# Seeding the score banks from ScalarE: an attention kernel with its maxima moved

## The chip, the cores and the metric

The kernel runs on the 8 cores of one Trainium2 chip, each core with its own 256 of the 2048 rows of x. The metric is the device time in microseconds of the slowest core. A profile of one execution was taken on the slowest of its cores.

## The reference

```python
x = L0_attn_x                                    # (1, 2048, 128), 16 heads of 64
xn = layernorm(x)
q, k, v = heads(xn @ w_qkv.T)
fenc = fourier @ w_fproj.T + b_fproj
q = q * cos + rotate_half(q) * sin + fenc
k = k * cos + rotate_half(k) * sin + fenc
attn = softmax(einsum('bhid,bhjd->bhij', q, k) * 64 ** -0.5)
out = heads_back(einsum('bhij,bhjd->bhid', attn, v)) @ w_out.T + b_out
# moe: 8 experts: router, top 2, capacity, silu hidden layer, down weights
x = x + out + moe(xn)
```

## The kernel before

Each core computes the attention of its 256 queries over all 2048 keys. Heads go in 8 pairs (64 rows of the array each), and a pair takes 8 turns of 256 keys, 64 turns in all: turn t belongs to pair t // 8. S.t stands for the event ("S", t), the scores of a turn.

- `scores(t)` (L428) fills the two PSUM banks of `scores_at`: for each of two blocks of 128 keys and each of two heads four products of 256 columns, high keys with high queries, high keys with low queries, low keys with high queries, and `share` with `mq`. `share` is 1/64 everywhere and `mq` holds minus the largest score of each query in each of a head's 64 rows, so the last product subtracts the maximum. The products of two heads use different halves of the array's rows.
- `exps(t)` (L635) on ScalarE takes Exp of 1024 columns of `scores_at` into one of four `probs` slots. The banks are single: S.(t+1) waits for Exp(t).
- `values(t)` (L454, event O) multiplies `probs` by `v` into `oT`, 16 products for the two turns of an even turn's event list. GpSimd adds up the `probs` for the denominators (`add_up`), VectorE does some of the last pair's.
- The maxima of the next pair, events `mx`, go through the ring of three PSUM banks: TensorE makes a 128x512 product (high keys and queries, chunk c of the keys, query block i, head h), VectorE reduces it into `mparts` (L904). After the last of 16 a reduction gives `mneg` (L909), minus the maxima. Event `me`: ScalarE copies `mneg` widened into `mwide` (L719). Event `mq`: TensorE transposes it by products with the identity, ScalarE copies the result to `mq` (L726).
- The keys of the next pair, chunk by chunk: `kk` three products into a `k_bank`, then on VectorE a product with the swapped sines (L871, a DMA turns it), with the cosines (L872), the sum with `fenc` (L877); `kf` adds the turned part (L884) and ScalarE casts to `kh` (L700); `kl` takes the rest on VectorE (L890). The next chunk but one waits for it.
- `qp`, `qs`, `qh`, `ql` make the queries of a coming pair, `v` the values of a coming group of two pairs (three products each, ScalarE copies out, L732 and L734), `den` and `pj` the denominators and the projection of the pair before, `fe` the encoding.

Every engine walks through one list, EVENTS, and takes its part of each event in that order. `make_plan()` writes it: START by hand, then for each turn t three parts, `rows` (S, mx, pj), `cols` (O, oc, fold, den, me) and `full` (the rest), in the order in which they were added, with the sorts at its end. Two rules of order matter here. The ring: an `mx` with h = 0 waits until the second event before it in the ring has been read, since it takes its own place and the next one's at once. And ScalarE and TensorE are in order: whatever waits holds up all that stands behind it. Three turns of one pair as the list had them before:

```
29: S.29 mx.4.2.1.0 mx.4.2.1.1 kf.4.3 qp.5 qs.5 kk.5.0 v.2.2
30: S.30 mx.4.3.0.0 mx.4.3.0.1 O.28 O.29 kl.4.3 wn.6 qh.5
31: mx.4.3.1.0 mx.4.3.1.1 S.31 me.4 kf.5.0 ql.5 kk.5.1 mq.4 v.2.3
```

Of the kernel before, what the change touches and what calls it, by code (L numbers as in the profile page):

```python
# [13 lines left out]
P = 128  # L14
# [3 lines left out]
DH = 64  # L18
# [56 lines left out]
def mx_events(p, c, i):  # L75
# [8 lines left out]
    ("wh", 1), *mx_events(0, 2, 0), ("ql", 0), ("rk", 0, 3), ("kk", 0, 3), ("vl",), ("f3", 3), *mx_events(0, 1, 1), ("wl", 1),  # L84
    ("kf", 0, 3), *mx_events(0, 2, 1), ("kn", 0, 2), *mx_events(0, 3, 0), ("gx",), ("kn", 0, 3), *mx_events(0, 3, 1), ("me", 0),
    ("kk", 1, 0), ("v", 0, 1), ("qp", 1), ("mq", 0), ("v", 0, 0),
# [13 lines left out]
WEIGHTS_AT, NEXT_WEIGHTS_AT = -13, -10  # L100
MAX_AT = ((-8, 0, 0), (-7, 0, 1), (-6, 1, 0), (-5, 1, 1), (-4, 2, 0), (-3, 2, 1), (-2, 3, 0), (-1, 3, 1))
FIRST_MAX_AT = ((-7, 0, 0), (-6, 0, 1), (-5, 1, 0), (-5, 1, 1), (-4, 2, 0), (-3, 2, 1), (-2, 3, 0), (-1, 3, 1))
MAX_TURNED_AT = -1
# [8 lines left out]
def make_plan():  # L112
# [15 lines left out]
    for p in range(PAIRS):  # L128
        b = TURNS * p
        last = p == PAIRS - 1  # L130
        at(cols, b + TURNS, "oc", p)
        if last:
            at(full, ALL - 1, "fold", p)
            at(cols, ALL, "dn")
            at(cols, ALL, "den", p)
        else:
            at(cols, b + TURNS, "fold", p)
            at(cols, b + DEN_AT, "den", p)
        at(full, b + WEIGHTS_AT, "wh", p)
        at(full, b + WEIGHTS_AT, "wl", p)  # L140
        if p >= 2:
            at(full, b + NEXT_WEIGHTS_AT - TURNS if p > 2 else 0, "wn", p)
        for s, c, i in FIRST_MAX_AT if p == 1 else MAX_AT:
            for ev in mx_events(p, c, i):
                at(rows, b + s, *ev)
        for h in range(2):
            at(rows, b + (TURNS + 2 if last else PROJ_AT), "pj", p, h)
    for c in range(CHUNKS):
        at(full, FENC_AT[c], "fe", c)
# [6 lines left out]
    for p in range(1, PAIRS):  # L156
        b = TURNS * p
        for c in range(CHUNKS):
            at(full, b + (KEYS_AT, FIRST_KEYS_AT)[p == 1][c], "kk", p, c)
    for p in range(1, PAIRS):  # L160
        at(cols, TURNS * p + MAX_TURNED_AT, "me", p)
        at(full, TURNS * p + MAX_TURNED_AT, "mq", p)
    for g in range(PAIRS // GROUP):
# [8 lines left out]
    for t in sorted({*rows, *cols, *full}):  # L172
        assert t >= 0
        if t % TURNS == TURNS - 1 and t < ALL:

            rows[t].sort(key=lambda ev: ev[0] != "mx")

        rows.get(t, []).sort(key=lambda ev: ev[0] != "pj")
        plan[t] = rows.get(t, []) + cols.get(t, []) + full.get(t, [])
# [23 lines left out]
def block_kernel(nc, x_in, w_in, wv_in, wf_in, wo_in, bo_in, wg_in, wd_in, cos_in, sin_in, swapped_in, four_in,  # L203
                 ident_in, tri_in, earlier_in, out):
    with ExitStack() as ctx:
# [18 lines left out]

        mq = [sb(f"mq{s}", [P, OWN], F32R) for s in range(2)]
        share, minus = sb("share", [P, 2 * P], F32R), sb("minus", [P, P], F32R)
# [14 lines left out]
        mparts, mneg = sb("mparts", [P, 2 * OWN_BLOCKS, CHUNKS]), sb("mneg", [P, 2 * OWN_BLOCKS])  # L241

        mwide = sb("mwide", [P, OWN_BLOCKS, P])
        inverse = sb("inverse", [P, OWN_BLOCKS, 2])
# [44 lines left out]
        q_turned, q_summed, q_high_done, q_low_done = sem("q_turned"), sem("q_summed"), sem("q_high_done"), sem("q_low_done")  # L289
        mneg_ready, mwide_ready = sem("mneg_ready"), sem("mwide_ready")  # L290
        scores_done, exp_done, values_done, summed = sem("scores_done"), sem("exp_done"), sem("values_done"), sem("summed")
# [121 lines left out]
        def _(pe):  # L413
# [14 lines left out]
            def scores(t):  # L428
                p, n = divmod(t, TURNS)
                s, sq = p % 2, p % QSETS  # L430
                if n == 0:
                    pe.wait_ge(q_low_done, p + 1)
                    wait_read(pe, ("mq", p))
                if t == 0:
                    for c in (2, 3):
                        wait_read(pe, ("xt", c))
                if n % 2 == 0:
                    wait_low(pe, CHUNKS * p + n // 2)
                if t:
                    pe.wait_ge(exp_done, t)  # L440
                for j in range(TURN):
                    at = slice(P * (TURN * n + j), P * (TURN * n + j + 1))
                    to = [scores_at[:, h, OWN * j:OWN * (j + 1)] for h in range(2)]
                    for h in range(2):
                        mm(to[h], kh[s][ROWS[h], at], qh[sq][ROWS[h], :], stop=False)
                    for h in range(2):
                        mm(to[h], kh[s][ROWS[h], at], ql[sq][ROWS[h], :], start=False, stop=False)
                    for h in range(2):
                        mm(to[h], kl[s][ROWS[h], at], qh[sq][ROWS[h], :], start=False, stop=False)
                    for h in range(2):  # L450
                        last = mm(to[h], share[ROWS[h], 0:P], mq[s][ROWS[h], :], start=False)
                last.then_inc(scores_done, 1)
# [27 lines left out]
            def fill(ev):  # L480
# [61 lines left out]
                elif kind == "mq":  # L542
                    pe.wait_ge(mwide_ready, ev[1] + 1)
                    for i_q in range(OWN_BLOCKS):
                        last = mm(to[:, P * i_q:P * (i_q + 1)], mwide[:, i_q, :], ident[:, :])
                elif kind == "ct":
# [84 lines left out]
        def _(act):  # L631
            act.wait_ge(first_set, 1)
            act.activation(first[:, 1:2], first[:, 0:1], ACT.Sqrt)

            def exps(t):  # L635
                act.wait_ge(scores_done, t + 1)
# [6 lines left out]
            def handle(ev):  # L643
# [4 lines left out]
                if kind == "hd":  # L648
                    to = slot(ev)
                    wait_filled(act, ev)  # L650
                if kind == "S":
                    exps(ev[1])
                elif kind == "xt":
                    at = slice(CHUNK * ev[1], CHUNK * (ev[1] + 1))
# [53 lines left out]
                elif kind == "qh":  # L708
# [4 lines left out]
                    act.copy(qh[p % QSETS][:, :], q_sum[:, :]).then_inc(q_high_done, 1)  # L713
                elif kind == "me":
                    act.wait_ge(mneg_ready, ev[1] + 1)
                    if ev[1]:
                        act.wait_ge(filled, is_full(("mq", ev[1] - 1)))
                    for i_q in range(OWN_BLOCKS):
                        ins = act.copy(mwide[:, i_q, :].rearrange("p (h r) -> p h r", h=2),  # L719
                                       mneg[:, :].rearrange("p (h i) -> p h i", i=OWN_BLOCKS)[:, :, i_q:i_q + 1].to_broadcast([P, 2, DH]))  # L720
                    ins.then_inc(mwide_ready, 1)
                elif kind == "mq":
                    p = ev[1]
                    if p >= 2:
                        act.wait_ge(scores_done, TURNS * (p - 1))
                    act.copy(mq[p % 2][:, :], to[:, 0:OWN]).then_inc(emptied["act"], 1)  # L726
                elif kind == "v":
# [22 lines left out]
        def _(dve):  # L750
# [74 lines left out]
            def handle(ev):  # L825
# [74 lines left out]
                elif kind == "mx":  # L900
# [4 lines left out]
                    if (c, i_q, h) == (CHUNKS - 1, OWN_BLOCKS - 1, 1):  # L905
                        wait_read(dve, ev)
                        if p:
                            dve.wait_ge(mwide_ready, p)
                        dve.tensor_reduce(mneg[:, :], mparts[:, :, :], AX.X, ALU.max, negate=True).then_inc(mneg_ready, 1)  # L909
# [160 lines left out]
```

## Time and profile before

| | |
|---|---|
| median of 3 runs | 287.66 us (286.27 to 288.87) |
| the profiled execution | 286.64 us |
| its slowest core's span | 284.9 us (the others 281.2 to 283.4) |
| TensorE, VectorE, ScalarE, GpSimd busy | 91%, 78%, 47%, 58% of the span |
| granted TensorE clock | 0.98 (others 0.988 to 0.994) |

The page lists for the slowest core the busy time of each engine, 40 slices of the span, the DMA queues, the chain of work that ended last, and the costliest groups of instructions. PE is TensorE's products, PEld its weight loads, DVE is VectorE, ACT ScalarE, POOL GpSimd. Products are pipelined, so records of neighbours overlap and their busy times add up to more than the time they take. "Idle before" is the engine's idle time ahead of an instruction, with what ended it.

### The profile page before, as it was taken

How to read it: one execution, taken by the hardware profiler on the slowest of the kernel's cores; microseconds unless marked ns; L12 is line 12 of the kernel's file. 1: busy time of each engine (PE TensorE's matmuls, PEld its weight loads, DVE VectorE, ACT ScalarE, POOL GpSimd, SP SyncE). 2: the span in 40 equal slices, each digit the busy share in tenths (PEclk: the TensorE clock that was granted, in tenths of full speed). 3: DMA queues.
4: the chain of work that ended last, by engine and by line, in shares of the span. 5: the costliest groups of instructions: out<-in, count | busy, mean ns of one | idle time of the engine just before them, and what ended most of it. 6: DMA issues, size and time to landing. Idle time of an engine off the chain costs nothing.

```text
span 284.9 us, 6276 instructions; the slowest of 8 cores (281.2 to 284.9 us)
## 1 busy us (share of the span) xinstructions
PE 260.5 (91%) x2385; PEld 193.9 (68%) x2385; DVE 223.0 (78%) x446; ACT 134.7 (47%) x240; POOL 164.0 (58%) x103
## 2 busy tenths in 40 slices
PE   7599896989899999999999999999999998798994
PEld 7486375767677767776777677767776785575663
DVE  2786787598879888988898879888889787479971
ACT  2367464454444454445444554455356535551221
POOL 0222514358856984788478847884788566620800
PEclk9779998899999999999999999999999999999999
DMA  6996014311311131113111211130112115000000
GB/s 119 269 280 217 2 36 104 103 33 25 84 40 26 37 82 28 30 39 87 24 29 41 74 34 31 39 83 22 26 39 51 26 39 171 16 0 2 0 2 20
DMA packets 10429, 17.20 MB, mean 60 GB/s; under 512 B 2486, under 2 KB 4120, under 8 KB 10144
## 3 DMA queue, kind: packets, MB, share of 16 engines
q1 hardware_dynamic: 10400, 16.81, 23.2%
q8 instruction: 19, 0.31, 0.5%
q14 instruction: 10, 0.08, 0.1%
HBM read 9.33 MB, written 0.13 MB: 33 GB/s over the span
## 4 chain that ended last, share of the span: by engine, by line
PE 73%; DVE 12%; issue 7%; ACT 4%; DMA 2%; SPq 1%; DVEq 0%; ACTq 0%
PE ring L415 24%; PE scores_at L415 22%; PE oT L415 20%; PE k_bank L415 7%; DVE mparts L904 4%; DVE k_bank L884 2%; DMA probs<-in_x 1%; ACT mwide L719 1%; DVE acc L948 1%; DVE cos L797 1%; DMA k_turn<-k_sin 1%; DVE probs L781 1%; SPq L392 1%; ACT v L734 1%; DVE kl L890 1%
## 5 line engine op out<-in xcount | busy, mean ns | idle before, releaser
L332 POOL TENSOR_TENSOR sums<-sums,probs 128x1024 f32<-128x1024 f32 x45 | 107.2, 2383 | 51.7 <-ACT probs L640 39.1
L904 DVE TENSOR_REDUCE mparts<-ring 128x1 f32<-128x512 f32 x128 | 82.1, 683 | 31.6 <-PE ring L415 31.2
L640 ACT ACTIVATE probs<-scores_at 128x1024 f32<-128x1024 f32 x64 | 66.1, 1032 | 78.2 <-PE scores_at L415 78.2
L415 PE MATMUL oT<-probs,v 128*64 128x256 f32 x512 | 62.5, 385 | 0.0
L415 PEld LDWEIGHTS oT<-probs,v 128*64 128x64 f32 x512 | 33.8, 136 | 21.0 <-issue 6.6
L415 PE MATMUL scores_at<-qh,kh 64*128 64x256 f32 x256 | 42.0, 323 | 0.8 <-issue 0.5
L415 PE MATMUL scores_at<-qh,kl 64*128 64x256 f32 x256 | 36.3, 278 | 0.0
L415 PE MATMUL scores_at<-ql,kh 64*128 64x256 f32 x256 | 36.3, 278 | 0.0
L415 PE MATMUL scores_at<-mq,share 64*128 64x256 f32 x256 | 36.2, 277 | 0.0
L700 ACT CAST kh<-k_bank 128x512 fp32r<-128x512 f32 x32 | 18.8, 587 | 34.8 <-DVE k_bank L884 30.2
L415 PE MATMUL ring<-kh,qh 64*128 64x512 f32 x128 | 29.2, 449 | 4.8 <-ACT logits L735 1.7
L415 PEld LDWEIGHTS scores_at<-qh,kh 64*128 64x128 f32 x256 | 24.3, 184 | 13.0 <-issue 9.3
L332 POOL TENSOR_TENSOR sums<-probs 128x1024 f32<-128x1024 f32 x7 | 16.7, 2387 | 19.1 <-ACT probs L640 19.1
L415 PEld LDWEIGHTS scores_at<-ql,kh 64*128 64x128 f32 x256 | 24.4, 186 | 0.3
L415 PEld LDWEIGHTS scores_at<-mq,share 64*128 64x128 f32 x256 | 24.5, 186 | 0.0
L415 PEld LDWEIGHTS scores_at<-qh,kl 64*128 64x128 f32 x256 | 24.4, 185 | 0.0
L872 DVE TENSOR_TENSOR k_bank<-k_bank,cos 128x512 f32<-128x512 f32 x32 | 22.1, 690 | 1.5 <-PE k_bank L415 1.5
L884 DVE TENSOR_TENSOR k_bank<-k_bank,k_turn 128x512 f32<-128x512 f32 x28 | 19.4, 691 | 3.2 <-DMA k_turn<-k_sin 3.2
L415 PEld LDWEIGHTS ring<-kh,qh 64*128 64x128 f32 x128 | 12.4, 184 | 13.9 <-DVE mparts L904 6.7
L877 DVE TENSOR_TENSOR k_bank<-k_bank,fenc 128x512 f32<-128x512 f32 x28 | 19.6, 700 | 1.2
L415 PE MATMUL ring<-wvh,xh 128*128 128x256 f32 (+1 forms) x64 | 19.4, 303 | 0.2 <-DVE mparts L904 0.2
L890 DVE TENSOR_TENSOR kl<-k_bank,kh 128x512 fp32r<-128x512 f32 x28 | 19.1, 682 | 0.2
(129 smaller groups left out, 429.8 us busy)
## 6 DMA issues: line engine op xcount, KB each, us to landing
k_turn<-k_sin SPq DMA_DIRECT2D x112, 64.0 KB, 2.1
w_raw<-in_w SPq DMA_DIRECT2D x6, 192.0 KB, 2.6
probs<-in_x SPq DMA_DIRECT2D x4, 256.0 KB, 6.6
cos<-in_cos SPq DMA_DIRECT2D x4, 256.0 KB, 10.5
sin<-in_sin SPq DMA_DIRECT2D x4, 256.0 KB, 10.7
swapped<-in_swapped SPq DMA_DIRECT2D x1, 1024.0 KB, 13.1
swapped<-in_wd SPq DMA_DIRECT2D x1, 1024.0 KB, 5.6
probs<-in_four SPq DMA_DIRECT2D x4, 196.0 KB
```

Source lines behind the costliest of these rows:

```text
L332: eng.tensor_tensor(to, to if n > 1 else old, new, ALU.add).then_inc(summed, 1)
L392: sp.dma_start(k_turns[n % 2][to:to + DH // 2, :], k_sins[n % 2][DH * h + 1 - half:DH * (h + 1):2, :])\
L415: return pe.matmul(o, l, r, start=start, stop=stop, skip_group_check=True)
L640: act.activation(probs[:, t % SLOTS, :, :, :].rearrange("p a b c -> p (a b c)"), scores_at[:, :, :].rearrange("p a b -> p (a b)"), ACT.Exp ...
L700: act.copy(kh[p % 2][:, CHUNK * c:CHUNK * (c + 1)], k_banks[n % 2][:, :]).then_inc(k_high_done, 1)
L719: ins = act.copy(mwide[:, i_q, :].rearrange("p (h r) -> p h r", h=2), mneg[:, :].rearrange("p (h i) -> p h i", i=OWN_BLOCKS)[:, :, i_q:i_q ...
L734: act.copy(v[g % 2][:, s, :], to[:, 0:GROUP * P])
L872: dve.tensor_tensor(k, k, cos[:, at], ALU.mult).then_inc(k_roped, 1)
L877: dve.tensor_tensor(k, k, fenc[:, at], ALU.add).then_inc(k_fenced, 1)
L884: dve.tensor_tensor(k, k, k_turns[n % 2][:, :], ALU.add).then_inc(k_summed, 1)
L890: dve.tensor_tensor(kl[p % 2][:, at], k_banks[n % 2][:, :], kh[p % 2][:, at].bitcast(F32), ALU.subtract).then_inc(k_rest_done, 1)
L904: dve.tensor_reduce(mparts[:, OWN_BLOCKS * h + i_q, c:c + 1], to[:, :], AX.X, ALU.max).then_inc(emptied["dve"], 1)
```

## The change

ScalarE now writes the seed. `begin(t)` copies `mq`, which holds minus the maxima of both heads over all 128 rows, four times side by side (2 heads, each for 2 blocks of keys) into `scores_at`, a copy of 1024 columns, after Exp(t-1) has finished; TensorE waits on `begun`, and all its score products accumulate. The four products with `mq` per turn are gone, 12 of 16 stay. For turns inside a pair `begin(t+1)` stands right behind Exp(t) in ScalarE's order; for the first turn of a pair it stands at S.t itself, ahead of Exp(t).

`me` and `mwide` go: TensorE transposes `mneg` straight from four columns, each broadcast as a 128x128 weight (four products for two), and ScalarE copies 512 columns to `mq`. `mq` now stands ahead of the key events in the last turn of a pair.

The last maxima of the next pair (chunk 3, query block 1) go from the eighth turn of a pair to the seventh, and where a turn has four maxima two stand ahead of its scores and two behind. In the first pair `fe`, `v`, `qs` and `qh` go ahead of the other `full` events of a turn.

```diff
...
@@ -98,8 +98,8 @@
...
-MAX_AT = ((-8, 0, 0), (-7, 0, 1), (-6, 1, 0), (-5, 1, 1), (-4, 2, 0), (-3, 2, 1), (-2, 3, 0), (-1, 3, 1))
-FIRST_MAX_AT = ((-7, 0, 0), (-6, 0, 1), (-5, 1, 0), (-5, 1, 1), (-4, 2, 0), (-3, 2, 1), (-2, 3, 0), (-1, 3, 1))
+MAX_AT = ((-8, 0, 0), (-7, 0, 1), (-6, 1, 0), (-5, 1, 1), (-4, 2, 0), (-3, 2, 1), (-2, 3, 0), (-2, 3, 1))
+FIRST_MAX_AT = ((-7, 0, 0), (-6, 0, 1), (-5, 1, 0), (-5, 1, 1), (-4, 2, 0), (-3, 2, 1), (-2, 3, 0), (-2, 3, 1))
...
@@ -145,6 +145,8 @@
...
+    for p in range(1, PAIRS):
+        at(full, TURNS * p + MAX_TURNED_AT, "mq", p)
...
@@ -157,9 +159,6 @@
...
-    for p in range(1, PAIRS):
-        at(cols, TURNS * p + MAX_TURNED_AT, "me", p)
-        at(full, TURNS * p + MAX_TURNED_AT, "mq", p)
...
@@ -171,11 +170,14 @@
...
     for t in sorted({*rows, *cols, *full}):
         assert t >= 0
-        if t % TURNS == TURNS - 1 and t < ALL:
-            rows[t].sort(key=lambda ev: ev[0] != "mx")
-        rows.get(t, []).sort(key=lambda ev: ev[0] != "pj")
+        maxima = [ev for ev in rows.get(t, []) if ev[0] == "mx"]
+        early = maxima[:2] if len(maxima) > 2 else []
+        rows.get(t, []).sort(key=lambda ev: ev[0] not in ("pj",) and ev not in early)
+        if t < TURNS:
+            full.get(t, []).sort(key=lambda ev: ev[0] not in ("fe", "v", "qs", "qh"))
         plan[t] = rows.get(t, []) + cols.get(t, []) + full.get(t, [])
     return plan
@@ -222,7 +224,7 @@
...
-        mq = [sb(f"mq{s}", [P, OWN], F32R) for s in range(2)]
+        mq = [sb(f"mq{s}", [P, 2, OWN]) for s in range(2)]
         share, minus = sb("share", [P, 2 * P], F32R), sb("minus", [P, P], F32R)
...
@@ -239,8 +241,6 @@
...
         mparts, mneg = sb("mparts", [P, 2 * OWN_BLOCKS, CHUNKS]), sb("mneg", [P, 2 * OWN_BLOCKS])
-        mwide = sb("mwide", [P, OWN_BLOCKS, P])
         inverse = sb("inverse", [P, OWN_BLOCKS, 2])
...
@@ -287,7 +287,7 @@
...
         q_turned, q_summed, q_high_done, q_low_done = sem("q_turned"), sem("q_summed"), sem("q_high_done"), sem("q_low_done")
-        mneg_ready, mwide_ready = sem("mneg_ready"), sem("mwide_ready")
+        mneg_ready, begun = sem("mneg_ready"), sem("scores_begun")
         scores_done, exp_done, values_done, summed = sem("scores_done"), sem("exp_done"), sem("values_done"), sem("summed")
...
@@ -430,25 +430,21 @@
...
                     pe.wait_ge(q_low_done, p + 1)
-                    wait_read(pe, ("mq", p))
                 if t == 0:
...
                     wait_low(pe, CHUNKS * p + n // 2)
-                if t:
-                    pe.wait_ge(exp_done, t)
+                pe.wait_ge(begun, t + 1)
                 for j in range(TURN):
...
                     for h in range(2):
-                        mm(to[h], kh[s][ROWS[h], at], qh[sq][ROWS[h], :], stop=False)
+                        mm(to[h], kh[s][ROWS[h], at], qh[sq][ROWS[h], :], start=False, stop=False)
                     for h in range(2):
...
                     for h in range(2):
-                        mm(to[h], kl[s][ROWS[h], at], qh[sq][ROWS[h], :], start=False, stop=False)
-                    for h in range(2):
-                        last = mm(to[h], share[ROWS[h], 0:P], mq[s][ROWS[h], :], start=False)
+                        last = mm(to[h], kl[s][ROWS[h], at], qh[sq][ROWS[h], :], start=False)
                 last.then_inc(scores_done, 1)
...
@@ -540,9 +536,9 @@
...
                 elif kind == "mq":
-                    pe.wait_ge(mwide_ready, ev[1] + 1)
-                    for i_q in range(OWN_BLOCKS):
-                        last = mm(to[:, P * i_q:P * (i_q + 1)], mwide[:, i_q, :], ident[:, :])
+                    pe.wait_ge(mneg_ready, ev[1] + 1)
+                    for n in range(2 * OWN_BLOCKS):
+                        last = mm(to[:, P * n:P * (n + 1)], mneg[:, n:n + 1].to_broadcast([P, P]), ident[:, :])
                 elif kind == "ct":
...
@@ -632,6 +628,19 @@
...
+            def begin(t):
+                if t:
+                    act.wait_ge(exp_done, t)
+                else:
+                    for c in (2, 3):
+                        wait_read(act, ("xt", c))
+                if t % TURNS == 0:
+                    wait_read(act, ("mq", t // TURNS))
+                now = mq[t // TURNS % 2]
+                act.copy(scores_at[:, :, :].rearrange("p h (j q) -> p h j q", j=TURN), now[:, :, None, :].to_broadcast([P, 2, TURN, OWN]))\
+                   .then_inc(begun, 1)
             def exps(t):
...
@@ -649,7 +658,11 @@
...
                 if kind == "S":
+                    if ev[1] % TURNS == 0:
+                        begin(ev[1])
                     exps(ev[1])
+                    if ev[1] % TURNS < TURNS - 1:
+                        begin(ev[1] + 1)
                 elif kind == "xt":
...
@@ -711,19 +724,11 @@
...
                     act.copy(qh[p % QSETS][:, :], q_sum[:, :]).then_inc(q_high_done, 1)
-                elif kind == "me":
-                    act.wait_ge(mneg_ready, ev[1] + 1)
-                    if ev[1]:
-                        act.wait_ge(filled, is_full(("mq", ev[1] - 1)))
-                    for i_q in range(OWN_BLOCKS):
-                        ins = act.copy(mwide[:, i_q, :].rearrange("p (h r) -> p h r", h=2),
-                                       mneg[:, :].rearrange("p (h i) -> p h i", i=OWN_BLOCKS)[:, :, i_q:i_q + 1].to_broadcast([P, 2, DH]))
-                    ins.then_inc(mwide_ready, 1)
                 elif kind == "mq":
...
                     if p >= 2:
-                        act.wait_ge(scores_done, TURNS * (p - 1))
-                    act.copy(mq[p % 2][:, :], to[:, 0:OWN]).then_inc(emptied["act"], 1)
+                        act.wait_ge(begun, TURNS * (p - 1))
+                    act.copy(mq[p % 2][:, :, :], to.rearrange("p (h q) -> p h q", h=2)).then_inc(emptied["act"], 1)
                 elif kind == "v":
...
@@ -905,7 +910,7 @@
...
                         if p:
-                            dve.wait_ge(mwide_ready, p)
+                            dve.wait_ge(filled, is_full(("mq", p - 1)))
                         dve.tensor_reduce(mneg[:, :], mparts[:, :, :], AX.X, ALU.max, negate=True).then_inc(mneg_ready, 1)
```

Besides, `("me", 0)` goes out of START.

## Rows read from the trace of the kernel before

**Rows 1.** Page, busy time: busy us, share of the span, instructions of each engine.
```profile
PE 260.5 (91%) x2385; PEld 193.9 (68%) x2385; DVE 223.0 (78%) x446; ACT 134.7 (47%) x240; POOL 164.0 (58%) x103
```

**Rows 2.** Page, the chain that ended last, shares of the span by engine.
```profile
PE 73%; DVE 12%; issue 7%; ACT 4%; DMA 2%; SPq 1%; DVEq 0%; ACTq 0%
```

**Rows 3.** Busy time by stretch: turns 24 to 31, 40 to 47, 48 to 55.
```profile
core 2: us, PE busy (x) PEld busy (x) DVE busy (x) ACT busy (x) POOL busy (x), PEclk, DMA share, GB/s
133.00:161.80 28.80, 28.06 (x282) 21.16 (x280) 24.21 (x44) 14.26 (x22) 21.19 (x13) 1.00 0.19 45
190.40:220.00 29.60, 28.04 (x281) 21.16 (x280) 24.73 (x45) 15.49 (x34) 21.77 (x14) 1.00 0.17 37
220.00:248.90 28.90, 26.26 (x269) 19.49 (x268) 19.97 (x36) 13.68 (x33) 18.62 (x10) 1.00 0.23 66
```

**Rows 4.** The critical chain from S.24 to S.32: start us, us, what.
```profile
133.14 1.15 PE scores_at L415 x15
134.29 0.24 PE ring L415 x2
134.53 1.88 PE oT L415 x16
136.40 1.14 PE scores_at L415 x16
137.55 0.23 PE ring L415 x2
137.78 0.89 PE k_bank L415 x3
138.67 0.71 PE ring L415 x6
139.38 1.15 PE scores_at L415 x14
...
150.46 1.14 PE scores_at L415 x16
...
154.15 1.15 PE scores_at L415 x15
...
157.83 0.98 PE scores_at L415 x16
...
159.76 0.49 ACT mwide L719 x2
...
160.38 1.39 PE ring L415 x10
...
161.78 1.22 PE scores_at L415 x16
```

**Rows 5.** Timeline of TensorE, two steps in S.25: start us, us, instruction.
```profile
136.79 0.28 PE L415 MATMUL scores_at<-mq,share 64*128 64x256 f32 x2
136.91 0.28 PE L415 MATMUL scores_at<-qh,kh 64*128 64x256 f32 x2
```

**Rows 6.** Groups by form: busy us, mean ns of one, idle before.
```profile
L415 PE MATMUL scores_at<-mq,share 64*128 64x256 f32 x256 | 36.2, 277 | 0.0
L732 ACT COPY v<-ring 128x512 f32<-128x512 f32 x24 | 14.1, 590 | 2.5 <-PE ring L415 2.3
L734 ACT COPY v<-ring 128x256 f32<-128x256 f32 x16 | 5.8, 386 | 0.0
```

**Rows 7.** Timeline of ScalarE: the Exps of turns 25 and 28.
```profile
137.59 1.03 ACT L640 ACTIVATE probs<-scores_at 128x1024 f32<-128x1024 f32 x1 [0.76 <-PE scores_at L415]
...
148.72 1.04 ACT L640 ACTIVATE probs<-scores_at 128x1024 f32<-128x1024 f32 x1
```

**Rows 8.** Timeline at turn 58: TensorE waits for the Exp ahead.
```profile
253.13 1.03 ACT L640 ACTIVATE probs<-scores_at 128x1024 f32<-128x1024 f32 x1 [0.56 <-PE scores_at L415]
...
254.30 0.38 PE L415 MATMUL scores_at<-qh,kh 64*128 64x256 f32 x2 [0.31 <-ACT probs L640]
```

**Rows 9.** Timeline of VectorE in turns 29 and 30.
```profile
151.87 1.29 DVE L904 TENSOR_REDUCE mparts<-ring 128x1 f32<-128x512 f32 x2 [0.84 <-PE ring L415]
...
154.00 0.41 DVE L899 TENSOR_TENSOR q_sum<-ring,cos 128x256 f32<-128x256 f32 x1
...
156.26 1.28 DVE L904 TENSOR_REDUCE mparts<-ring 128x1 f32<-128x512 f32 x2
```

**Rows 10.** TensorE by stretch: busy, granted clock, DMA share, GB/s.
```profile
44.00:48.00 4.00, 1.91 (x19) 1.00 0.28 62
48.00:50.00 2.00, 1.85 (x6) 0.59 0.83 142
...
244.00:248.00 4.00, 2.40 (x29) 1.00 0.00 0
```

More of the change, by code:

```diff
@@ L84 @@
     ("wh", 1), *mx_events(0, 2, 0), ("ql", 0), ("rk", 0, 3), ("kk", 0, 3), ("vl",), ("f3", 3), *mx_events(0, 1, 1), ("wl", 1),
-    ("kf", 0, 3), *mx_events(0, 2, 1), ("kn", 0, 2), *mx_events(0, 3, 0), ("gx",), ("kn", 0, 3), *mx_events(0, 3, 1), ("me", 0),
+    ("kf", 0, 3), *mx_events(0, 2, 1), ("kn", 0, 2), *mx_events(0, 3, 0), ("gx",), ("kn", 0, 3), *mx_events(0, 3, 1),
     ("kk", 1, 0), ("v", 0, 1), ("qp", 1), ("mq", 0), ("v", 0, 0),
```

## Prediction

> **What bounds the kernel now.** I read the page's busy shares first: TensorE is busy for 91% of the span, VectorE for 78%, ScalarE for 47% [rows 1]. The chain that ended last, by engine, says the same from the other side: 73% of it is TensorE [rows 2]. Then the busy time by pair of heads: from turn 24 to turn 32 TensorE has 28.06 of 28.80 us, VectorE 24.21, ScalarE only 14.26, all at a granted clock of 1.00 [rows 3]. So TensorE sets the pace, VectorE is some 15% behind it, and ScalarE looks free. But a busy share doesn't show an engine's place in a loop. The change puts ScalarE between two score turns, so I walk the chain of the pair of turns 24 to 31 [rows 4] piece by piece. S.t is the scores of turn t.
>
> **What is removed.** Each turn has four products of `mq` with `share`. They run two at a time on half the rows: after the `mq` products that start at 136.79 the next ones start at 136.91, 0.12 us later [rows 5]. A turn has two such steps, and the critical S is 1.14 to 1.15 us [rows 4], so S becomes 0.91 to 0.92 us. The form's 36.2 us of busy time [rows 6] is not the gain, since its records of 277 ns lie over their neighbours; the gain is 64 x 2 x 0.1175 = 15.0 us at most. The copies into `mwide` also go. The chain has 0.49 us of them in turn 31 with some 0.8 us of waiting ahead of them [rows 4], and half of that wait lies beside the key products.
>
> **What is added to the score loop.** After exp(t) ScalarE writes 128x1024 values into the score banks (`begin(t+1)`), and S.(t+1) waits for it. No row has this copy. From below it is one 128x512 copy, 590 ns, from above two of them, 1.18 us [rows 6]. The nearest row is the Exp of as many elements, 1.03 us [rows 7]; from 256 to 512 elements a copy grows from 386 to 590 ns [rows 6], so 512 more would give 590 + 408 = 1.00. I take 1.04 us. The Exp starts 0.05 us after the products end (S.25 ends at 136.40 + 1.14 = 137.54, Exp at 137.59 [rows 4, 7]). Waiting for its own Exp costs the copy about 0.04. TensorE's first product after a wait for ScalarE comes 0.14 after the Exp ends (253.13 + 1.03 to 254.30 [rows 8]). From the end of one S to the start of the next there are now at least 0.05 + 1.03 + 0.04 + 1.04 + 0.13 = 2.29 us. Before, the work in that gap was 0.24 + 1.88 = 2.12 after S.24 and 0.23 + 0.89 + 0.71 = 1.83 after S.25 [rows 4]. That eats the saving: from Exp to Exp the floor is 2.29 + 0.92 + 0.05 = 3.26 us, where turn 24 had 3.25.
>
> The Trainium skill (ScalarE: Activation LUTs, What it computes) says that ScalarE reaches PSUM with less latency than SBUF. No row here has ScalarE writing PSUM. [...]
>
> **Walk through one pair, turn by turn.** Turn 24 starts at the same time in both.
> - Turns 24 to 28: the floors nearly equal the old times (Exp(26) at 140.62 for 140.70). Turn 26 has denominators and projection, which cover its copy. Exp(28) at 148.72 [rows 7] is released by ScalarE's `v` copy behind a `kh` cast that waits for VectorE, which before had waited for the projection of turn 26. That isn't moved by the shorter S. Change: 0.
> - S.29: 148.72 + 1.03 + 0.04 + 1.04 + 0.13 = 150.96, for 150.46 before. **+0.5.** Behind the wait on TensorE stand the maxima of turn 29, the query products, the keys and `v`.
> - S.30: the first two maxima of chunk 3 now stand ahead of it. In the ring of three they take the places of the maxima of turn 29 and of `qp`, so TensorE waits until VectorE has read `qp`. Before, VectorE started on turn 29's maxima at 151.87, and ended `qp` at 154.00 + 0.41 [rows 9]. It starts 0.28 later now, so 154.7; with the wake-up and 0.3 to 0.4 for two products S.30 starts at 155.15, for 154.15. **+1.0.**
> - S.31: the last two maxima stand right behind S.30, and the first of them waits until VectorE has read the first of chunk 3. VectorE reaches that after three key operations, 156.26 before [rows 9], now 156.54, read by 157.25. S.30 ends at 156.07, so TensorE stands for 1.2 us, with the values O.28 and O.29 (1.88 us) queued behind. S.31 starts at 157.25 + 0.3 + 1.88 + 0.05 = 159.5, for 157.83. **+1.7.**
> - S.32: four transposes for two, 0.88 for 0.44 (part of the 1.39 piece at 160.38 [rows 4]); keys 0.9, `v` 0.7; no wait for `mwide`. But `begin(32)` stands in ScalarE's order at S.32, behind the copy of the last `v` that TensorE makes before S.32. So after `v`: 0.06 + 0.59 + 0.04 + 1.04 + 0.13 = 1.86 us in which TensorE has nothing. From the end of S.31: 0.9 + 0.9 + 0.7 + 1.86 = 4.35, and 159.5 + 0.92 + 4.3 gives 164.7, for 161.78. **+2.9 for the pair.**
>
> **Sum.** Pairs 1 to 4 have this form: 4 x 2.9 = 11.6 us. Pair 5 (turns 40 to 47, 29.6 us [rows 3]) has shorter `v` pieces, two in each odd turn, and before it already waited for ScalarE there; its S.46 comes +0.6, S.47 +1.1, S.48 +2.4. Pair 6 (28.9 us, VectorE 19.97 [rows 3]) has no query work and no keys at its end; the maxima don't wait, the wait for the last `v` stays: +0.9. Pair 7 is led by VectorE's routing and then by TensorE with four turns: the savings of 0.24 where no copy shows, the floor of 3.26 for 3.02 elsewhere: -0.2. The first pair: `begin(0)` puts S.0 some 2 us later (mq copy, `v` copy, then the seed), but `fe` and `v` now go ahead of the keys and fill a stretch in which TensorE waited and fell to a clock of 0.59 [rows 10]; I put it at 0, bounds -1.5 and +2.5. Sum 11.6 + 2.4 + 0.9 - 0.2 = 14.7. The profiled execution took 286.6 us (span 284.9), so 301.3; the median of the runs shown is 1.0 above it, so I say **302 us**. The unknown copy enters some three times a pair: each 0.1 us is 2 us in all, and between its bounds (0.59 and 1.18) that is -9 to +3.
>
> **Rivals.**
> 1. *Only part of the waits* (0.17). If VectorE is less behind at turns 29 and 30 than in the trace, because the late S.29 gives it room, the ring waits go and +0.5 and the seam's 1.2 stay: 1.3 to 1.7 a pair. 6 x 1.5 = 9 less the last pair's: 295 us. For it: VectorE has 4.6 us to spare in a pair [rows 3]. Against: between 151.87 and 156.26 it works without a gap [rows 9].
> 2. *The copy is hidden, and it gets faster* (0.07). Place: the gap between two S. The smallest gap of 1.83 leaves 1.83 - 1.25 = 0.58 us for the copy; if it takes less, TensorE keeps its own pace, the 15.0 us come off, the `mwide` waits of 0.7 a pair go (5), and transposes add 3. With 2 to 4 us for the seams that is 286.6 - 13 = 274. Against: 0.58 is just under the lower bound of 0.59, and the ring waits would still have to be away.
> 3. *TensorE's clock falls too* (0.10). The one fall so far came after a stretch with 1.91 of 4 us busy, to 0.59 (half rate, 1.2 GHz), while 2.40 of 4 kept it at 1.00 [rows 10]. From S.30 to S.32 I forecast 3.1 us idle in about 10. If a fall comes at each seam, it costs some 1 to 2 us in six pairs: 308 us. The Trainium skill (TensorE: Matmul & The Clock Gate, Part 1) says that too little activity halves the clock; by that rule the drop at 48 us agrees, and seams with long waits are where it would come.
> 4. *No change to speak of* (0.06): the gain of S and a smaller loss meet, 286 to 290; it takes a copy near 0.6 us and half the ring waits.
>
> **How the numbers follow.** My forecast has 0.60, the rivals 0.17, 0.07, 0.10 and 0.06. The likeliest one's own range is 297 to 306. To hold 8 in 10 I take in rival 1 and most of rival 3: 291 to 310. About 1% is what a measurement of this kernel tells from no change. Faster by more than 1%: 0.07; within 1%: 0.07, rival 4 and a bit of rival 1; slower: 0.86.
>
> **What would show it.** Right: a copy into `scores_at` of about 1.04 us, 64 times; Exp to Exp never under 3.2 us; TensorE idle for about 1.9 us ahead of S.16, S.24 and so on, released by ScalarE; an idle of about 1.2 us behind S.30 ahead of a maximum, released by VectorE's `mparts`; ring waits ahead of S.30; pairs 1 to 4 of 31 to 32 us. Wrong: pairs under 28 us, a copy under 0.6 us, a clock under 1.00 at the seams, or VectorE idle at turn 30 with no wait of TensorE for it.

## The result and the profile after

The changed kernel takes 309.25 us (median of 4 runs, 308.84 to 309.58), against 288.12 us for the kernel before beside it: ratio 1.074, 95% interval 1.069 to 1.080. The profiled execution took 309.58 us, on its slowest core 307.8 us from first to last instruction. In some executions the cores of one die run at a lower clock and take some per cent longer; the ratios below leave these out, and e6_half_seed, of which one execution alone was free of it, has none.

The page of the changed kernel, answering to [rows 1, 2]: busy time, the slices of the granted clock, and the chain that ended last.

```profile
PE 259.7 (84%) x2161; PEld 186.5 (61%) x2161; DVE 223.9 (73%) x446; ACT 196.6 (64%) x288; POOL 163.8 (53%) x103
...
PEclk9899997997999979979899999999999999779998
...
PE 50%; DVE 21%; ACT 18%; issue 7%; DMA 1%; DVEq 0%; ACTq 0%
```

TensorE's share of the chain fell from 73% to 50%. ScalarE, at 4% before, has 18%, and VectorE went from 12% to 21%. TensorE, the busiest engine, has gone from 91% to 84% of the span: more of the time is now in hand-overs between engines.

The groups of the page answer to [rows 6] (busy us, mean ns of one, then idle before):

```profile
L649 ACT ACTIVATE probs<-scores_at 128x1024 f32<-128x1024 f32 x64 | 65.9, 1030 | 70.1 <-PE scores_at L415 70.1
...
L641 ACT COPY scores_at<-mq 128x1024 f32<-128x1024 f32 x64 | 65.2, 1019 | 1.9
L415 PE MATMUL scores_at<-qh,kh 64*128 64x256 f32 x256 | 43.5, 328 | 19.8 <-ACT scores_at L641 19.6
```

The seed's copy takes 1.02 us, and TensorE stands 19.6 us for it ahead of the first score products, where the same products had waited 0.3 us for ScalarE.

The turns 24 to 32 of the forecast fell into a stretch with a fall of the clock (below), so I show turns 29 to 32 by the chain, where the clock was full. It answers to [rows 4], from S.29 at 163.14 to S.32 at 176.97:

```profile
162.07 1.02 ACT scores_at L641
163.10 0.04 issue
163.14 0.98 PE scores_at L415 x12
164.12 0.28 PE ring L415
...
166.60 0.33 DVE q_sum L904
...
168.17 0.70 DVE k_bank L882
168.87 0.60 DVE mparts L909
...
169.51 0.50 PE ring L415 x2
170.01 1.88 PE oT L415 x16
171.89 0.91 PE scores_at L415 x8
172.80 1.09 PE ring L415 x8
173.89 0.69 PE k_bank L415 x3
174.58 0.71 PE ring L415 x6
...
175.80 1.03 ACT scores_at L641
176.83 0.14 issue
176.97 1.00 PE scores_at L415 x12
```

Three things are to be read. S.29 follows the seed, not TensorE's own work. Between 164.4 and 169.5 the chain is VectorE's: the second pair of chunk 3's maxima waits until the first has been read, with 1.88 us of value products behind it. And from 175.29 to 176.97 TensorE waits for ScalarE. The timelines of TensorE show the two waits in the ring and at the seam:

```profile
167.05 0.50 PE L415 MATMUL ring<-kh,qh 64*128 64x512 f32 x2 [0.39 <-DVE q_sum L904]
...
169.51 0.50 PE L415 MATMUL ring<-kh,qh 64*128 64x512 f32 x2 [1.26 <-DVE mparts L909]
...
172.73 1.16 PE L415 MATMUL ring<-ident,mneg 128*128 128x128 f32 x8
...
176.97 0.39 PE L415 MATMUL scores_at<-qh,kh 64*128 64x256 f32 x2 [1.69 <-ACT scores_at L641]
```

In what follows a pair's length is the time from one Exp to the eighth after it, and the pair compared is turns 32 to 40. Here are its first and last Exp on core 2, before the change (28.6 us, the same on every core) and after it (31.3 us):

```profile
163.04 1.02 ACT L640 ACTIVATE probs<-scores_at 128x1024 f32<-128x1024 f32 x1 [0.64 <-PE scores_at L415]
...
191.66 1.02 ACT L640 ACTIVATE probs<-scores_at 128x1024 f32<-128x1024 f32 x1 [0.57 <-PE scores_at L415]
```
```profile
177.98 1.02 ACT L649 ACTIVATE probs<-scores_at 128x1024 f32<-128x1024 f32 x1 [1.16 <-PE scores_at L415]
...
209.30 1.02 ACT L649 ACTIVATE probs<-scores_at 128x1024 f32<-128x1024 f32 x1 [1.16 <-PE scores_at L415]
```

In the changed kernel this pair takes 31.3 us, or 32.8, or 34.4, in steps of some 1.5 us, by core, and so do its neighbours. The steps are falls of TensorE's granted clock. On the slowest core, TensorE by stretch, answering to [rows 10]:

```profile
137.00:141.00 4.00, 4.00 (x33) 0.79 0.14 47
141.00:145.00 4.00, 2.32 (x24) 1.00 0.16 37
145.00:149.00 4.00, 4.00 (x23) 0.57 0.14 33
...
262.00:265.00 3.00, 3.00 (x22) 0.51 0.17 68
```

The chain shows the same: O.22 and O.23 take 3.45 us, for 1.88 at the full clock. In 145 to 149 us the granted mean of 0.57 is mostly the lower level of 1.2 GHz; ahead of it TensorE had been busy for 2.32 of 4 us. The Trainium skill (TensorE: Matmul & The Clock Gate, Part 1) says that too little activity halves the clock; the stretch above agrees.

The falls lie behind the two long waits. In pairs 1 to 4 the eight cores have 14 of them: ten lengthen the first turn of a pair, behind the seam, and four the seventh, behind the wait in the ring. The last line above is another: in pair 6 (turns 48 to 56) every core has one, between 254 and 265 us.

### The profile page after: what moved, and what is told of

The parts are those of the page before. It is cut to its first block, busy times and chain, and to the rows that moved or that the text cites. A ratio compares the mean times of both kernels' runs of the same rounds, so it can differ in the third digit from the quotient of the medians.

```text
span 307.8 us, 5870 instructions; the slowest of 8 cores (300.7 to 307.8 us)
## 1 busy us (share of the span) xinstructions
PE 259.7 (84%) x2161; PEld 186.5 (61%) x2161; DVE 223.9 (73%) x446; ACT 196.6 (64%) x288; POOL 163.8 (53%) x103
## 4 chain that ended last, share of the span: by engine, by line
PE 50%; DVE 21%; ACT 18%; issue 7%; DMA 1%; DVEq 0%; ACTq 0%
PE oT L415 15%; PE ring L415 15%; PE scores_at L415 15%; ACT scores_at L641 8%; ACT probs L649 6%; DVE mparts L909 5%; PE k_bank L415 5%; DVE k_bank L889 3%; DVE acc L953 2%; DMA probs<-in_x 1%; DVE k_bank L877 1%; DVE k_bank L882 1%; DVE k_sin L876 1%; ACT wh L680 1%; ACT v L737 1%
## 5 line engine op out<-in xcount | busy, mean ns | idle before, releaser
L415 PE MATMUL oT<-probs,v 128*64 128x256 f32 x512 | 70.6, 423 | 0.0
L641 ACT COPY scores_at<-mq 128x1024 f32<-128x1024 f32 x64 | 65.2, 1019 | 1.9
L415 PE MATMUL scores_at<-qh,kh 64*128 64x256 f32 x256 | 43.5, 328 | 19.8 <-ACT scores_at L641 19.6
L415 PEld LDWEIGHTS oT<-probs,v 128*64 128x64 f32 x512 | 37.1, 149 | 24.6 <-issue 11.5
L415 PEld LDWEIGHTS scores_at<-qh,kh 64*128 64x128 f32 x256 | 26.3, 191 | 37.8 <-issue 28.3
L415 PE MATMUL scores_at<-ql,kh 64*128 64x256 f32 x256 | 38.0, 283 | 0.0
L415 PE MATMUL scores_at<-qh,kl 64*128 64x256 f32 x256 | 37.8, 281 | 0.0
L876 DVE TENSOR_TENSOR k_sin<-k_bank,swapped 128x512 f32<-128x512 f32 x28 | 19.2, 684 | 17.8 <-PE k_bank L415 17.8
L332 POOL TENSOR_TENSOR sums<-probs 128x1024 f32<-128x1024 f32 x7 | 16.7, 2388 | 27.1 <-ACT probs L649 27.1
L415 PEld LDWEIGHTS scores_at<-ql,kh 64*128 64x128 f32 x256 | 26.4, 191 | 0.2
L415 PEld LDWEIGHTS scores_at<-qh,kl 64*128 64x128 f32 x256 | 26.2, 190 | 0.0
L882 DVE TENSOR_TENSOR k_bank<-k_bank,fenc 128x512 f32<-128x512 f32 x28 | 19.6, 699 | 1.2
```

The lines of the kernel that those rows point to most:

```text
L332: eng.tensor_tensor(to, to if n > 1 else old, new, ALU.add).then_inc(summed, 1)
L415: return pe.matmul(o, l, r, start=start, stop=stop, skip_group_check=True)
L641: act.copy(scores_at[:, :, :].rearrange("p h (j q) -> p h j q", j=TURN), now[:, :, None, :].to_broadcast([P, 2, TURN, OWN]))\
L876: dve.tensor_tensor(k_sins[n % 2][:, :], k, swapped[:, at], ALU.mult).then_inc(k_sined, 1)
L882: dve.tensor_tensor(k, k, fenc[:, at], ALU.add).then_inc(k_fenced, 1)
```

## The experiments

All are changes of the changed kernel unless said otherwise. "Pair" is turns 32 to 40 on a core without a fall of the clock in them.

| kernel | seed | products with mq | event list | pair, us | ratio to before (interval) |
|---|---|---|---|---|---|
| before | no | yes | old | 28.6 | 1 |
| changed | 1024 columns | no | new | 31.3 | 1.074 (1.069 to 1.080) |
| e1_no_seed | no | no | new | 28.9 | 1.020 (1.011 to 1.028) |
| e2_keep_busy | 1024 | no | new | 31.3 | 1.062 (1.052 to 1.073) |
| e3_old_order | 1024 | no | old | 30.1 | 1.049 (1.041 to 1.057) |
| e4_direct | no | yes | old | 28.1 | 0.985 (0.974 to 0.996) |
| e4b_direct_again, the same kernel | no | yes | old | 28.1 | 0.988 (0.984 to 0.992) |
| e5_v_first | 1024 | no | new, v first | 30.9 | 1.059 (1.054 to 1.064) |
| e6_half_seed | 512 | no | new | 30.3 | none |
| e7_bare | no | no | old | 27.7 | 0.982 (0.975 to 0.989) |
| e8_direct_new_order | no | yes | new | 29.6 | 1.012 (1.006 to 1.018) |
| e10_direct_busy | no | yes | old | 28.1 | 0.993 (0.990 to 0.997) |

**The seed taken away.**

```diff
-                pe.wait_ge(begun, t + 1)
+                if t:
+                    pe.wait_ge(exp_done, t)
...
-                        mm(to[h], kh[s][ROWS[h], at], qh[sq][ROWS[h], :], start=False, stop=False)
+                        mm(to[h], kh[s][ROWS[h], at], qh[sq][ROWS[h], :], stop=False)
...
-                    if ev[1] % TURNS == 0:
-                        begin(ev[1])
...
-                    if ev[1] % TURNS < TURNS - 1:
-                        begin(ev[1] + 1)
```

> The changed kernel without the seed: ScalarE's copy into the score banks is gone, the first product of a bank starts it anew, and TensorE waits for the Exp ahead as before the change. The maxima are not subtracted at all, so part of the computation is left out (the softmax is the same but for rounding). All else, the order of the maxima too, is as in the changed kernel. My theory (the seed's copy makes a floor from Exp to Exp and a wait at the seam, the new order of the maxima costs on its own): 288 to 292 us, some 18 us under the changed kernel, and not under the kernel before, although 15 us of products are gone. Rival (the order of the maxima costs nothing, it is all the copy): 271 to 276 us.

Measured: 295.6 us, ratio 1.020. The rival that put all on the copy misses by 20 us. The time is also 3.6 us above my own range: a pair without a fall is 28.9 us, 0.3 over the kernel before, but single pairs are 30.5 to 31 long on most cores, whose clocks are 0.953 to 0.972; on the core with 0.988 the span is 282.1 us, on the slowest, with 0.953, 293.5. Without the seed there is no wait at the seam, and all 15 falls of pairs 1 to 4 lie in the seventh turn, behind the wait in the ring (1.26 us, as in the changed kernel). So even with the products gone and no seed the new list is not under the kernel before.

Exp(32) and Exp(40) of this kernel, timeline of ScalarE on its first core:

```profile
163.01 1.02 ACT L650 ACTIVATE probs<-scores_at 128x1024 f32<-128x1024 f32 x1 [0.32 <-PE scores_at L415]
...
191.87 1.02 ACT L650 ACTIVATE probs<-scores_at 128x1024 f32<-128x1024 f32 x1 [0.32 <-PE scores_at L415]
```

**Idle products in the waits.**

```diff
+            def keep(count):
+                for _ in range(count):
+                    mm(oT[:, OWN:2 * OWN], share[:, 0:P], share[:, :], start=False, stop=False)
...
+                if n == 0 and t:
+                    keep(15)
                 pe.wait_ge(begun, t + 1)
...
+                    if kind == "mx" and ev[1] and ev[2:] == (CHUNKS - 1, 1, 0):
+                        keep(9)
```

> The changed kernel with idle products of 256 columns on the free half of the value bank: 15 at each seam ahead of the wait for the seed, 9 ahead of the second pair of chunk 3's maxima. They fit into waits of 1.9 and 1.2 us. Theory (the falls of TensorE's granted clock behind the long waits cost some 8 us of the 21): clock at 0.99 as before the change, time 300 to 303 us. Rival (the loss is in the waits alone, and what looks like slow products is something else, such as ScalarE in the same banks): 309 to 312 us.

Measured: 307.2 us, 2 us less than the changed kernel. That lies between my theory (300 to 303) and the rival (309 to 312), and the two ratios' intervals overlap, so the total decides little; the pairs do. TensorE from turn 8 to turn 40 on the same core, first with the idle products, then the changed kernel:

```profile
80.00:240.00 160.00, 150.20 (x1385) 1.00 0.17 39
```
```profile
80.00:240.00 160.00, 136.41 (x1234) 0.97 0.17 39
```

With the waits filled, pairs 1 to 4 are 31.3 to 31.8 us on all eight cores and no step of 1.5 is left in them. They are just as long as the changed kernel's pairs without a fall, so the waits for ScalarE and VectorE stayed, and the steps are the clock. That the total gains so little has two reasons in the trace. Outside these pairs falls remain, in pair 6 on seven of the eight cores. And the idle products take time where a wait is shorter than they are: pair 5 is 0.4 us longer than in the changed kernel, and pair 6, with a fall in both, 32.3 us for 30.9.

**The old event list with the seed.** MAX_AT, the sorts and the place of `mq` as before.

```diff
-... (-2, 3, 0), (-2, 3, 1))
+... (-2, 3, 0), (-1, 3, 1))
...
-        maxima = [ev for ev in rows.get(t, []) if ev[0] == "mx"]
-        early = maxima[:2] if len(maxima) > 2 else []
+        if t % TURNS == TURNS - 1 and t < ALL:
+            rows[t].sort(key=lambda ev: ev[0] != "mx")
```

> The changed kernel with the event list of before: the last maxima in the eighth turn ahead of its scores, the transposed maxima behind the keys, the other sorts as before. The seed stays. Theory (the new order costs 1.0 to 1.5 us a pair in ring waits, and feeds the clock's falls): 297 to 302 us. Rival (the order brings what it seems to be for, the maxima earlier at the seam, and the copy alone costs): 310 to 315 us.

Measured: 303.6 us, ratio 1.049; a pair of 30.1 us. The new order costs 1.3 us of the 2.7 a pair, as the theory has it, and the rival (that it helps) falls; the total is 1.6 us above my range. The wait of 1.26 us in the ring is gone here, the 1.69 us at the seam stay, and the falls of pairs 1 to 4 now all lie at the seam. Exp(32) and Exp(40) on core 1:

```profile
169.48 1.02 ACT L646 ACTIVATE probs<-scores_at 128x1024 f32<-128x1024 f32 x1 [1.16 <-PE scores_at L412]
...
199.53 1.02 ACT L646 ACTIVATE probs<-scores_at 128x1024 f32<-128x1024 f32 x1 [1.16 <-PE scores_at L412]
```

**The new event list without the seed, products kept.** The kernel before with direct transposes (shown below, e4_direct) and the changed kernel's `make_plan`.

> The kernel before with direct transposes (as in e4_direct, 28.1 us a pair) and with the new event list: the maxima in the seventh turn, two ahead of its scores and two behind. No seed, all products. Theory (the order alone makes TensorE wait for VectorE's reading of the query part and of the first maxima of chunk 3): 29.0 to 29.4 us a pair without a fall, some 1.1 more than e4_direct, total 291 to 296 us. Rival (the order only hurts together with the seed): 28.1 us a pair, 284 to 288 us.

Measured: 292.5 us, ratio 1.012, a pair of 29.6 us: 1.5 more than with the old list, and above the 29.0 to 29.4 that I expected. The order costs 1.5 us a pair with all products and no seed, 1.3 with the seed (e3_old_order), and 1.2 with neither (e1_no_seed over e7_bare). So it costs much the same with and without the seed, and the two costs stand beside each other.

**Half a seed.**

```diff
-                act.copy(scores_at[:, :, :].rearrange(...), now[:, :, None, :].to_broadcast([P, 2, TURN, OWN]))
+                act.copy(scores_at[:, 0:1, :].rearrange(...), now[:, 0:1, None, :].to_broadcast([P, 1, TURN, OWN]))
...
-                        mm(to[h], kh[s][ROWS[h], at], qh[sq][ROWS[h], :], start=False, stop=False)
+                        mm(to[h], kh[s][ROWS[h], at], qh[sq][ROWS[h], :], stop=False)
```

> The changed kernel with half the seed: ScalarE copies 512 columns into one of the two banks, and the first products of both banks start anew, so the maxima are not subtracted (that part of the computation is left out). Waits and order are the changed kernel's. Theory (the length of the copy counts twice a pair, at the eighth turn's seam and ahead of the sixth turn's scores, 0.43 us each): a pair without a fall at 30.4 to 30.6 us for 31.3 with the whole seed, total 300 to 304. Rival (the hand-over between the engines counts, not the length): 31.2 us a pair. Rival (the length counts in every turn): 28.8 us a pair.

Measured: a pair of 30.3 us, 1.0 less, for a copy of 592 ns instead of 1019. 0.43 us come off twice, at the seam and ahead of the sixth turn's scores, and another 0.2 in the first three turns. Both rivals (31.2 and 28.8 us) fall. The one execution that can be compared took 299.9 us.

```profile
L641 ACT COPY scores_at<-mq 128x512 f32<-128x512 f32 x64 | 37.9, 592 | 1.9
```

**The values ahead in the last turn.**

```diff
+        if t % TURNS == TURNS - 1:
+            full.get(t, []).sort(key=lambda ev: ev[0] != "v")
```

> The changed kernel with the values of the coming pairs ahead of the transposes and the keys in the last turn of a pair. ScalarE's copy of v is then out of the way of the seed at the seam, and the key products stand behind the transposes, beside ScalarE's copy of mq and its seed. Theory (TensorE's 1.9 us at the seam are the v copy and the seed in a row behind the last product): 0.9 us a pair less, pairs without a fall of the clock at 30.4 for 31.3 us, total 302 to 305 us. Rival (the seam is set by VectorE's maxima or by the cast of the keys on ScalarE): 31.3 a pair, 308 to 311 us.

Measured: 305.3 us, a pair of 30.9: 0.4 less, between my theory's 0.9 and the rival's nothing. The chain of this kernel at the seam says why:

```profile
197.44 0.93 ACT probs L651
198.37 0.08 ACT v L739
198.45 0.38 issue
198.83 0.60 ACT kh L715
199.43 0.50 ACT mq L733
...
200.01 1.03 ACT scores_at L643
201.03 0.14 issue
201.17 0.86 PE scores_at L417 x10
```

Once `v` is out of the way, ScalarE has Exp, `v`, `kh`, `mq` and the seed one behind the other, 3.6 us of work between two scores. As long as ScalarE does these five in a row, the order of TensorE can't shorten the seam; another order of ScalarE's was not run. The four us that the total gains are more than 0.4 a pair: TensorE waits 1.27 us at the seam for 1.69, and no core has a fall in pairs 1 to 4, though the wait of 1.26 us in the ring is as long as before. What decides whether such a wait brings a fall was not settled.

**Neither seed nor products, old list.** The edits of e1_no_seed and e3_old_order together.

> No seed, no products with the maxima, and the event list of before: what is left when the price is taken off and only the gain stands. The maxima are not subtracted (left out). Theory: TensorE's chain gives back 8 x 0.235 and the wait for the widened maxima, so 26.5 to 27.3 us a pair without a fall of the clock, total 275 to 281 us: the products cost what the prediction took from them. Rival (VectorE holds the pair at its own pace, or the falls of the clock eat it): 28 us a pair or more, 284 us or more.

Measured: 283.5 us, ratio 0.982, a pair of 27.6 to 27.7 us. That is what the change brings when the seed and the new order cost nothing, 1.0 us a pair under before, not the 1.9 of products and 0.7 of waiting that I had expected: the theory's total of 275 to 281 us was wrong. The chain of this kernel in the pair of turns 32 to 40:

```profile
167.56 0.62 DVE k_bank L883
...
168.20 0.59 ACT kh L707
...
176.27 0.70 DVE k_bank L876
176.97 1.19 DVE mparts L903 x2
...
178.67 1.29 DVE mparts L903 x2
179.96 0.02 issue
179.99 0.18 DVE mneg L908
180.17 0.14 issue
180.30 1.84 PE ring L412 x14
```

A shorter S moves TensorE to the next wait for VectorE. Beside e4_direct below, which has the products and else the same order (28.1 us), five of the eight gaps between Exps are some 0.24 us shorter; but the one to Exp(36), behind VectorE's `k_bank` and the cast to `kh`, is 0.24 longer, and the one to Exp(40), where the transposes wait for `mneg`, 0.54 longer. So of the 1.9 us of products a pair gets 0.4; the rest of the 1.0 comes from the direct transposes.

**A version that beats both: the transposes alone.** The kernel before, with this one part of the change. Two halves of 64 columns are used, so the result has the old shape and the copy to `mq` stays.

```diff
-                    pe.wait_ge(mwide_ready, ev[1] + 1)
+                    pe.wait_ge(mneg_ready, ev[1] + 1)
                     for i_q in range(OWN_BLOCKS):
-                        last = mm(to[:, P * i_q:P * (i_q + 1)], mwide[:, i_q, :], ident[:, :])
+                        for h in range(2):
+                            n = OWN_BLOCKS * h + i_q
+                            last = mm(to[ROWS[h], P * i_q:P * (i_q + 1)], mneg[:, n:n + 1].to_broadcast([P, DH]), ident[:, :])
```

> The kernel before with only one thing of the change: the widened copy of the maxima on ScalarE is gone, and TensorE transposes the maxima straight from broadcast columns (four products on half the columns of the array each for two). The products that subtract the maximum stay. Theory: the wait of 0.7 us a pair ahead of the transposes goes, 283 to 285 us, 1 to 2% under the kernel before. Rival (the wait is set by VectorE's last maxima, and longer transposes eat it): 287 to 289 us.

> The same kernel as e4_direct (the kernel before, the maxima transposed straight from broadcast columns, no widened copy), timed more often, since its interval of the first time reached from 0.974 to 0.996. Theory: 0.6 us less in pairs 1 and 0.5 in the others, 7 x 0.5 to 0.6 = 4 us: ratio 0.983 to 0.990. Rival (the first gain was the spread of the clock's falls in the first pair): 0.995 or more.

Measured: ratio 0.985 (0.974 to 0.996) and, with more runs, 0.988 (0.984 to 0.992), 285.2 us. A pair is 28.1 us for 28.6: the transposes no longer wait 0.7 us for `mwide`, and four of half the width take 0.66 us for the two wide ones' 0.68. It is the one part of the change that gains in the whole kernel, and it keeps the subtraction.

**Idle products in turn 1 on top.**

```diff
                     if n >= 2:
+                        if (p, c) == (1, 2):
+                            keep(12)
                         wait_low(pe, n - 2)
```

> e4_direct with 12 idle products of 256 columns on the free half of the value bank, ahead of the wait for the low keys in turn 1 (TensorE stood there for 1.51 us before, and its clock fell to 0.59 right behind). Theory (what costs behind a long wait is the fall of the clock, about 1.5 us for one): 1 to 2 us less than e4_direct, ratio 0.978 to 0.986, granted clock of all cores 0.99 and more. Rival (the fall comes anyway, or the stretch is not on the chain): the same as e4_direct.

Measured: 286.2 us, ratio 0.993 (0.990 to 0.997), no gain over the same without them, so my theory of the total falls here. From 40 to 60 us the granted clock is 1.00 on all eight cores, where four of e4b_direct_again's have 0.91: the idle products do keep it up. Four cores ran at 0.998 or 0.999 over the whole span; the others, at 0.974 to 0.988, fell before the first turn, and two of them again in the last pair. The gain is lost again in pair 1, which takes 0.6 to 1.0 us more on five cores; why, was not settled.

## Why the prediction was right, and where it was off

The direction and the range (291 to 310) held, the range by less than 1 us: 309.25 lies outside the 297 to 306 of the likeliest case, and the likeliest value of 302 was 7 us low. The waits on ScalarE and VectorE are where the forecast has them. What the sum left out is the falls of the clock: without them its sum nearly holds, in part because errors cancel.

Of the signs named ahead, these came true: the copy, the waits ahead of the seam, ahead of S.30 and behind it, and pairs of 31 to 32 us where the clock is full. "Never under 3.2 us" from Exp to Exp failed narrowly (3.14). And "a clock under 1.00 at the seams", which was named as a sign of being wrong, was seen on every core.

- *The seed's copy, 1.04 us.* 1.019 measured; the floor of 3.26 from Exp to Exp is 3.14 to 3.16, mainly since the hand-over on TensorE's side was 0.04 us in some turns for my 0.13.
- *Turns 24 to 28: 0.* In the pair of turns 32 to 40 Exp(36) comes 15.3 us after the start of S.32, for 15.6 before: -0.3. Exp(28) and its like do hang on VectorE's chain, as e7_bare shows, but one of the shorter scores came through.
- *S.29: +0.5.* All Exps below are of turns 36 to 40. The first gap went from 2.92 to 3.16 us; with scores 0.24 shorter their start is some 0.5 later. Taking the seed away brings 0.49 here (e1_no_seed 2.67).
- *S.30: +0.5 more.* Exp to Exp 3.68 to 4.13, +0.45, with the 0.39 us of waiting for the query part in the trace. *S.31: +0.7 more.* 3.49 to 4.55, +1.05; the wait for the first maxima is 1.26 us for my 1.2.
- *S.32: +1.2 more.* 4.13 to 5.15, +1.0, with 1.69 us of idle time at the seam for my 1.86. All of the pair, with the -0.3 above: +2.7 for my +2.9. Counted up from e7_bare's 27.7 it is 1.2 for the order (e1_no_seed) and 2.4 for the seed, of which 0.5 lies ahead of the scores of the sixth turn (from 2.67 to 3.16) and 1.8 at the seam (3.39 to 5.16).
- *Rival 3, the falls of the clock.* This is what made the difference, and I gave it 0.10 as a case apart. It should have been a term of the sum: on the slowest core pairs 2 and 3 are 34.4 and 32.8 us for 31.3, 4.6 us. With the falls in its first pair (1.6), pair 6 (some 1.2) and last pair (1.4) I estimate 8.8 us from the same trace. Its span grew by 22.9 us; without the falls that is 14.1, for the 14.7 of the sum. The size of 1.5 us a fall was right, and so was the place behind the seam; that the wait in the ring brings them too, that a core has its own number of them, and that the metric takes the worst core, was not in my sum. e2_keep_busy removes the falls in pairs 1 to 4.
- *The first pair, 0.* It costs 2.4 us on the slowest core, near the upper bound. Exp(0) comes 1.45 later there, 2.0 as the mean of the eight cores, as forecast. From Exp(0) to Exp(5) the turns are 2.5 us shorter. But from Exp(5) to Exp(8) they take 14.6 us for 11.2, 1.6 of it a fall: I had walked those turns for the later pairs and did not apply them here.
- *The last pair, -0.2.* It takes 28.5 for 27.1 us there; on the cores 4 to 6 it is 27.1, so this is a fall too (TensorE's clock is 0.72 from 270 to 276 us). *Pair 6, +0.9*: measured +2.0, with a fall in it. On the two cores of e5_v_first without a fall there the pair takes 29.9 us, 0.2 of it a longer last gap than here, so some 0.8 of the 2.0 is waiting and 1.2 the fall. The forecast had no wait of the maxima in this pair; they do wait, 1.53 us, for ScalarE to read `logits` out of the ring. *Pair 5, +2.4*: measured +2.0.
- *The worth of the removed products, 15 us at most.* Far off as a gain: e7_bare has them removed at no price and gains 5 us in all, most of it by the direct transposes, and rival 2's 274 us was not to be had. Its 13 us came from TensorE's 91%, although the walk itself put turns 26 to 28 and 30 on VectorE.

## What to carry to other kernels

An engine that looks half idle may still have no room at the one point where two engines hand a buffer to and fro: before work is moved to it, lay the new chain (Exp, copy, hand-over) beside the shortest gap that the other engine fills now, here 2.29 us beside 1.83. Where a list is reordered over a ring of few buffers, ask for each product whose reading frees its place, and what large work stands behind it. And a new wait of 1 to 2 us in a kernel whose TensorE was hardly ever idle is also a risk for its clock, which the slowest core pays.

## What was not expected of the hardware

- A fall of the granted clock costs 1.5 to 1.7 us where TensorE sets the pace (31.3, 32.8, 34.4 us for one and the same pair), and comes at different pairs on the eight cores of one run. It came behind waits of only 1.3 and 1.7 us.
- ScalarE's copy of 1024 columns from SBUF into PSUM takes 1.019 us, as long as an Exp of as many from PSUM to SBUF (1.030). The Trainium skill (ScalarE: Activation LUTs, Step-by-step: what each stage is for) calls PSUM the port of lower latency for ScalarE's output; here the copy into PSUM is 0.01 us shorter than the Exp out of it, and since they also read from opposite sides, the port by itself is not measured.
- TensorE takes weights broadcast from a single column at no extra price: four such transposes of 128 columns took 0.91 us (172.73 to 173.64), two from a written copy 0.44 (160.38 to 160.82 in the kernel before).
